# Graph attention with residual norm: x of all groups but the first transposed by VectorE in 32x32 blocks

### What is the reference?

```python
# x: (128, 128, 768) f32, adj: (128, 128, 128) f32, Wq/Wk/Wv: (768, 768), 12 heads of 64
q = split_heads(x @ Wq + bq); k = split_heads(x @ Wk + bk); v = split_heads(x @ Wv + bv)
scores = einsum('bhqd,bhkd->bhqk', q, k) / sqrt(64) + beta * adj[:, None]
scores = where(adj[:, None] > 0, scores, -9e15)
out = einsum('bhqk,bhkd->bhqd', softmax(scores), v)     # heads put side by side again
result = layernorm(x + out, axis=-1)
```

### Which lines change?

x of every group but the first is loaded by four DMAs in rows of 32 floats (128 bytes), which put each 32x32 block of the matrix at the place that it has in the transpose; VectorE then turns the inside of the blocks, 128x512 at a time, into a new buffer. ScalarE rounds and VectorE takes the remainder from that buffer in six chunks of 128x512, instead of eight tiles of 128x384 from PSUM. TensorE no longer touches x of these groups, and its wait at a group's start is for the last remainder. The load of x waits for the last block transpose instead of for TensorE's last transpose; VectorE's small constants come after the first tile of v in the sixth stage. Group 0 is done as before.

```diff
@@ -73,15 +74,13 @@
 
 
     V_TILES = [[(0, 0), (1, 0)], [(2, 0)], [(3, 0)], [(0, 1)], [(1, 1)], [(2, 1), (3, 1)]]
-    X_TILES = [[], [], [], [(0, 0), (0, 1), (1, 0)], [(1, 1), (2, 0), (2, 1)], [(3, 0), (3, 1)]]
-    V_AT, X_AT, Q_AT, K_AT = {}, {}, [], []
+    X_TURNS = [[], [], [0, 1], [2, 3], [4, 5], []]
+    X_CHUNKS = [[], [], [], [0, 1], [2, 3], [4, 5]]
+    V_AT, Q_AT, K_AT = {}, [], []
     at = 0
     for hp in range(PAIRS):
         for tile in V_TILES[hp]:
             V_AT[tile] = at
-            at += 1
-        for tile in X_TILES[hp]:
-            X_AT[tile] = at
             at += 1
         Q_AT.append(at)
         K_AT.append(at + 1)
@@ -104,24 +103,24 @@
 
     START = Group(0, 0, 0)
     END = Group(GROUPS - 1, 0, 1)
-
-    def nth(i, k):
-
-        return k - sum(x < k for x in X_AT.values()) if i is END else k
+    BLOCK = 32
 
     def tiles(i, k, more=0):
 
-        return i.count(TILES, FIRST_TILES + nth(i, k) + 1 + more)
+        return i.count(TILES, FIRST_TILES + k + 1 + more)
 
     def v_nth(i, tile):
         return i.count(2 * GB, list(V_AT).index(tile) + 1)
 
-    def x_nth(i, tile):
-        return i.count(2 * GB, FIRST_X.index(tile) + 1)
+    def x_nth(i, c):
+
+        return i.count(C, c + 1 - C)
 
     out_g = out.rearrange("(n g) r d -> n r g d", g=GB)
     x_g = x.rearrange("(n g) r d -> n r g d", g=GB)
     adj_g = adj.rearrange("(n g) r k -> n r g k", g=GB)
+
+    x_blocks = x.rearrange("(n g) r d -> n (g r) d", g=GB).rearrange("n (i a) (c j b) -> n j a c i b", a=BLOCK, j=4, b=BLOCK)
 
     ctx = ExitStack()
     with ctx:
@@ -157,6 +156,8 @@
         w_hi = sb("w_hi", [P, C, 3 * D], F16)
         w_lo = sb("w_lo", [P, C, 3 * D], F16)
         x_in = sb("x_in", [P, GB, D])
+        x_mixed = x_in[:, :, :].rearrange("p g d -> p (g d)").rearrange("p (c r) -> p c r", r=ROWS)
+        x_turned = sb("x_turned", [P, C, ROWS])
         xT_even = sb("xT_even", [P, 2, C, ROWS], F16)
         y_even = sb("y_even", [P, GB, D])
         xT = [xT_even[:, :, :, :], xT_odd]
@@ -244,6 +245,9 @@
         x_step = sem("x_step")
         x_spread = sem("x_spread")
         x_hi_ready = sem("x_hi_ready")
+        x_is_turned = sem("x_is_turned")
+        x_rounded = sem("x_rounded")
+        x_split = sem("x_split")
         const_step = sem("const_step")
         closed_ready = sem("closed_ready")
         mask_ready = sem("mask_ready")
@@ -318,7 +322,7 @@
             return None if first else (i.before(), hp - stages + PAIRS)
 
         def ps_of(i, k):
-            return proj_ps[nth(i, k) % BANKS]
+            return proj_ps[k % BANKS]
 
         def loop(engine, end):
             return nc.Fori(1, end, 2, engines=[engine.engine], hint_back_edge=True)
@@ -343,10 +347,16 @@
                 wait_alone(sp, mask_ready, i.count(1, 1))
                 sp.dma_start(adj_in[:, :, :], adj_g[i.next().index()]).then_inc(adj_loaded, 16)
 
-            def load_x(i):
-
-                wait_alone(sp, proj_ready, tiles(i, X_AT[FIRST_X[-1]]))
-                sp.dma_start(x_in[:, :, :], x_g[i.next().next().index()]).then_inc(x_loaded, 16)
+            def load_x(n):
+                for j in range(4):
+                    at = slice(j * BLOCK, (j + 1) * BLOCK)
+                    sp.dma_start(x_mixed[at, :, :].rearrange("a c (i b) -> a c i b", b=BLOCK),
+                                 x_blocks[n, j]).then_inc(x_loaded, 16)
+
+            def load_next_x(i):
+
+                wait_alone(sp, x_is_turned, x_nth(i.next(), C - 1))
+                load_x(i.next().next().index())
 
             def store_y(i):
                 wait_alone(sp, normed, i.count(1, 1))
@@ -366,7 +376,7 @@
                 if not first:
                     store_y(i.before())
                 if far and not last:
-                    load_x(i)
+                    load_next_x(i)
                 if not last:
                     load_y(i, first)
 
@@ -381,7 +391,7 @@
                     sp.dma_start(adj_in[:, :, :], adj_g[0]).then_inc(adj_loaded, 16)
                     sp.dma_start(y[0], x_g[0]).then_inc(y_loaded, 16)
             sp.wait_ge(proj_ready, FIRST_TILES)
-            sp.dma_start(x_in[:, :, :], x_g[1]).then_inc(x_loaded, 16)
+            load_x(1)
             group(START, first=True)
             with loop(sp, GROUPS - 3) as i:
                 group(Group(i, 0, 1))
@@ -543,19 +553,13 @@
                     if first:
                         pe.wait_ge(proj_free, FIRST_TILES)
                     else:
-                        pe.wait_ge(proj_free, tiles(i.before(), X_AT[FIRST_X[-1]]))
+                        pe.wait_ge(x_split, x_nth(i, C - 1))
                 for tile in V_TILES[hp]:
                     project_v(i, tile, first)
                 if hp == 1 and first:
                     pe.wait_ge(w_step, OTHERS_SCALED - 3)
                     pe.matmul(attn_ps[:, :2 * P], ones_b[:, :], diag[:, 0:2, :].rearrange("p a b -> p (a b)"),
                               start=True, stop=True).then_inc(w_spread, 1)
-                if not last:
-                    for tile in X_TILES[hp]:
-                        if X_AT[tile] == min(X_AT.values()):
-                            pe.wait_ge(x_loaded, i.count(16, 16))
-                        pe.wait_ge(proj_free, tiles(i, X_AT[tile], -BANKS))
-                        transpose_x(ps_of(i, X_AT[tile]), *tile)
                 if summed:
                     transpose_probs(*summed, 0)
                 project(i, hp, 0, first)
@@ -625,10 +629,18 @@
                                ps_of(i, k)[:, :VH].rearrange("p (h d) -> p h d", d=HD),
                                ACT.Copy, scale=DOWN).then_inc(v_hi_ready, 1)
 
-            def x_rounded(ready, i, tile, ps):
-                if tile == FIRST_X[0]:
+            def x_chunk_rounded(i, c):
+                if c == 0:
                     act.wait_ge(x_step, i.count(X_STEPS, X_STEPS))
-                act.wait_ge(proj_ready, ready)
+                act.wait_ge(x_is_turned, x_nth(i, c))
+                act.activation(xT[i.parity][:, 0, c, :], x_turned[:, c, :], ACT.Copy,
+                               scale=x_scale[:, 0:1]).then_inc(x_rounded, 1)
+
+            def first_x_rounded(n, tile):
+                i, ps = START, proj_ps[n % BANKS]
+                if n == 0:
+                    act.wait_ge(x_step, X_STEPS)
+                act.wait_ge(proj_ready, n + 1)
                 g, x_half = tile
                 chunks = slice(x_half * C // 2, (x_half + 1) * C // 2)
                 act.activation(xT[i.parity][:, 0, chunks, g * N:(g + 1) * N],
@@ -667,8 +679,8 @@
 
                     act.wait_ge(w_split, C + 8)
                 if not last:
-                    for tile in X_TILES[hp]:
-                        x_rounded(tiles(i, X_AT[tile]), i.next(), tile, ps_of(i, X_AT[tile]))
+                    for c in X_CHUNKS[hp]:
+                        x_chunk_rounded(i.next(), c)
                 if summed:
                     pT_hi_of(*summed, 1)
                 qk_rounded(i, hp, 0)
@@ -688,7 +700,7 @@
 
             act.wait_ge(pool_set, 2)
             for n, tile in enumerate(FIRST_X):
-                x_rounded(n + 1, START, tile, proj_ps[n % BANKS])
+                first_x_rounded(n, tile)
             for n in range(C):
                 round_piece(W_V, n)
             round_piece(W_Q, 0)
@@ -741,8 +753,19 @@
                 dve.wait_ge(x_step, i.count(X_STEPS, 9))
                 dve.tensor_scalar(x_scale[:, :], x_inv[:, :], TOP, None, ALU.mult).then_inc(x_step, 1)
 
-            def x_rest(i, tile, ps):
-                dve.wait_ge(x_hi_ready, x_nth(i, tile))
+            def turn_x(i, c):
+
+                since(dve, x_split, x_nth(i, c) - C)
+                dve.transpose(x_turned[:, c, :], x_mixed[:, c, :]).then_inc(x_is_turned, 1)
+
+            def x_chunk_rest(i, c):
+                dve.wait_ge(x_rounded, x_nth(i, c))
+                dve.scalar_tensor_tensor(xT[i.parity][:, 1, c, :], x_turned[:, c, :], x_scale[:, 0:1],
+                                         xT[i.parity][:, 0, c, :], ALU.mult, ALU.subtract).then_inc(x_split, 1)
+
+            def first_x_rest(n, tile):
+                i, ps = START, proj_ps[n % BANKS]
+                dve.wait_ge(x_hi_ready, n + 1)
                 g, x_half = tile
                 chunks = slice(x_half * C // 2, (x_half + 1) * C // 2)
                 rows = slice(g * N, (g + 1) * N)
@@ -951,7 +974,7 @@
                 if hp == 0 and not first:
                     y_stats(i.before(), 0)
                 if hp == 1 and not last:
-                    dve.wait_ge(x_loaded, i.count(16, 16))
+                    dve.wait_ge(x_loaded, i.count(64, 64))
                     x_tops(i.next(), range(2))
                 if hp == 4 and not first:
                     layernorm(i.before(), range(GB // 2))
@@ -959,6 +982,8 @@
                     layernorm(i.before(), range(GB // 2, GB)).then_inc(normed, 1)
                 for tile in V_TILES[hp]:
```

(13 more changed lines are left out.)

### What does the profiler show before the change?

The page is one execution under the profiler, slowest core; times in us unless marked ns, Lnnn a source line. Parts: engine busy times, 40 slices in busy tenths (PEclk is TensorE's granted clock), DMA queues, the critical chain, the costliest instruction groups (busy, mean ns, idle before and its releaser), DMA issues.

```text
span 2882.0 us, 63950 instructions
## 1 busy us (share of the span) xinstructions
PE 2822.4 (98%) x23075; PEld 1654.1 (57%) x23075; DVE 2022.6 (70%) x6531; ACT 1284.7 (45%) x2931; POOL 984.1 (34%) x911
## 2 busy tenths in 40 slices
PE   5999999999999999999999999999999999999997
PEld 2555555555555555555555555555555555555554
DVE  7777676767776776776677767667667777677765
ACT  2444444444444444444444444444444444444443
POOL 1333332333333333333333333333333333333332
PEclk9999999999999999999999999999999999999998
DMA  5110111101111101111011111011110111110111
GB/s 177 49 41 31 71 70 71 67 11 65 70 71 70 51 21 70 71 70 67 16 59 71 70 71 57 15 71 70 71 67 23 53 70 71 70 63 9 71 45 45
DMA packets 78401, 171.06 MB, mean 59 GB/s; under 512 B 2512, under 2 KB 28112, under 8 KB 78096
## 3 DMA queue, kind: packets, MB, share of 16 engines
q1 hardware_dynamic: 77920, 166.47, 16.0%
q0 software_dynamic: 176, 0.40, 0.1%
HBM read 116.53 MB, written 50.33 MB: 58 GB/s over the span
## 4 chain that ended last, share of the span: by engine, by line
PE 96%; DVE 2%; ACT 1%; issue 0%; DMA 0%; POOL 0%; SPq 0%; DVEq 0%; POOLq 0%; ACTq 0%
PE proj_ps L467 18%; PE proj_ps L468 17%; PE proj_ps L469 17%; PE proj_ps L485 9%; PE proj_ps L486 9%; PE proj_ps L487 9%; PE pT_ps L515 6%; PE score_ps L500 5%; PE proj_ps L508 3%; PE attn_ps L535 2%; PE attn_ps L537 2%; PE attn_ps L536 2%; DVE w_lo L715 0%; DVE w_max L710 0%; DMA x_in<-in_x_dram 0%
## 5 line engine op out<-in xcount | busy, mean ns | idle before, releaser
L642 ACT ACTIVATE w_raw<-w_raw,negmax 128x128 f32<-128x128 f32 x1536 | 490.6, 390 | 245.6 <-DVE negmax L904 243.3
L648 ACT ACTIVATE w_raw<-pT_ps 128x512 f16<-128x512 f32 x384 | 229.2, 597 | 748.6 <-PE pT_ps L515 748.6
L409 POOL TENSOR_TENSOR k_lo<-qk,k_hi 128x512 f16<-128x512 f32 x192 | 245.9, 1281 | 728.6 <-ACT k_hi L617 728.6
L904 DVE CUSTOM_DVE_ANT_0 w_raw<-score_ps,mask,s_back 128x128 f32<-128x128 f32 x1536 | 446.7, 347 | 43.7 <-PE score_ps L500 41.8
L467 PE MATMUL proj_ps<-xT_even,w_hi 128*128 128x512 f16 x1152 | 438.8, 381 | 7.9 <-DVE w_lo L715 6.0
L468 PE MATMUL proj_ps<-xT_even,w_hi 128*128 128x512 f16 x1152 | 437.9, 380 | 0.0
L467 PE MATMUL proj_ps<-w_raw,w_hi 128*128 128x512 f16 x1152 | 437.9, 380 | 0.0
L469 PE MATMUL proj_ps<-xT_even,w_lo 128*128 128x512 f16 x1152 | 437.7, 380 | 0.0
L468 PE MATMUL proj_ps<-w_raw,w_hi 128*128 128x512 f16 x1152 | 436.9, 379 | 0.0
L469 PE MATMUL proj_ps<-w_raw,w_lo 128*128 128x512 f16 x1152 | 436.9, 379 | 0.0
L887 DVE SCALAR_TENSOR_TENSOR v_lo<-proj_ps,v_hi 128x384 f16<-128x384 f32 x256 | 142.6, 557 | 338.8 <-ACT v_hi L624 338.7
(11 more groups left out here) (116 smaller groups left out, 5559.0 us busy)
## 6 DMA issues: line engine op xcount, KB each, us to landing
x_in<-in_x_dram SPq DMA_DIRECT2D x31, 1536.0 KB, 7.0
y_even<-in_x_dram SPq DMA_DIRECT2D x16, 1536.0 KB, 9.5
w_raw<-in_x_dram SPq DMA_DIRECT2D x16, 1536.0 KB, 9.5
out_dram<-y_even SPq DMA_DIRECT2D x16, 1536.0 KB, 5.7
out_dram<-w_raw SPq DMA_DIRECT2D x15, 1536.0 KB, 5.7
adj_in<-in_adj_dram SPq DMA_DIRECT2D x32, 256.0 KB, 2.8
w_raw<-in_L_gnn_Wv_dram SPq DMA_DIRECT2D x6, 384.0 KB, 10.8
w_raw<-in_L_gnn_Wq_dram SPq DMA_DIRECT2D x6, 384.0 KB, 7.6
```

The lines of the kernel that those rows point to most:

```text
L409: pool.tensor_tensor(lo[:, hp % 2, :], qk32[:, is_k, :], hi[:, hp % 2, :], ALU.subtract).then_inc(qk_ready, 1)
L642: done = act.activation(probs[:, half, g, :], probs[:, half, g, :], ACT.Exp, bias=negmax[:, at:at + 1], scale=-1.0)
L648: act.activation(pT_hi[:, half, :, :], pT_ps[:, :].rearrange("p (g n) -> p g n", n=N), ACT.Copy, scale=P_SCALE).then_inc(pT_rounded, 1)
L904: done = dve.tensor_tensor_reduce(probs[:, half, g, :], score_ps[half][:, rows], mask[:, i.parity, g, :], s_back[:, i.parity:i.parity + 1] ...
```

### How fast was the old version?

| | before |
|---|---|
| time, median of 3 runs | 2884.59 us (2883.55 to 2884.81) |
| profiled execution: time / span | 2883.77 / 2882.0 us |
| busy over the span: PE / DVE / ACT / POOL | 2822.4 (98%) / 2022.6 (70%) / 1284.7 (45%) / 984.1 (34%) us |
| busy in one group, 1000 to 1089 us: PE / DVE / ACT / POOL | 88.87 / 61.91 / 40.12 / 30.55 us |
| granted TensorE clock there | 1.00 |
| chain of waits, share of the span | PE 96%, DVE 2%, ACT 1% |
| of it, transposes of x on TensorE (L508) | 3% |
| DMA queue of SyncE, whole run | 77920 packets, 166.47 MB, 16.0% of 16 engines |
| x of one group (1536 KB), from issue to landing | 7.0 us |

### What was expected?

The prediction took TensorE to set the time, with the chain of waits on it for 96% of the span. From 2884.6 us it took 81 us of transposes off and added 4 us for VectorE: 2808 us, range 2797 to 2845.

### Did it help?

New time over old: 0.9697, so faster.

The changed kernel takes 2795.88 us (median of 4 runs, 2795.44 to 2796.52), the kernel before 2884.7 us on the same chip (2883.55 to 2885.37): 88.8 us less, ratio 0.9697 with a 95% interval of 0.9685 to 0.9709.

A forecast was written before the change was run, and what follows sets the result against it.

The forecast's parts named there:

- the prediction's 81 us: TensorE, 31 groups: 24 float32 transposes of x removed at 108 ns each, 2.6 us per group, all on the path.
- The allowance of 4 us for VectorE's additions: Over the run, for VectorE's remainders and block transposes standing ahead of q and k evictions: 4 us added.
- VectorE's 65 to 68 us: VectorE's predicted work per group after the change, up from 62 us, said to fit in about 86 us.
- a budget of 29 us: Load of x: two stages of 14.8 us from issue in the sixth stage to first read in the next group's second.
- The strongest case against: Load of x at 0.06 us per 128-byte row: 46 us, VectorE waits 17 us in 30 groups, about 3310 us; slower: 0.17.

### Why was the prediction right in direction and main cause, and what its argument lacked?

**The main cause.** TensorE set the time, and the change took 744 float32 transposes of x from it without leaving it anything to wait for. With as many transposes put back on it in the changed kernel, outside the banks of the projections, the time was 2877.2 us: 81 us above the 2795.9 us of the changed kernel, and 80.8 us, 108.6 ns each, above the 2796.4 us that it took in a later set of runs with x loaded in long rows. The prediction had taken 81 us for them, from one timeline in which six transposes took 0.65 us. That step was right within what one set of runs differs from the next.

**Why it could be cashed: x also left the banks.** The prediction took for granted that time taken off a busy TensorE is time gained. The kernel before shows TensorE nearly without a gap (busy in 965.8 of 966.7 us over eleven groups), and that hid a dependence. TensorE writes its products in turn into four banks of PSUM, its output memory. In the fourth and fifth stage of a group the turns went to a tile of v, three tiles of x, then q: q's projection came four tiles after a v tile and so into the same bank, which ScalarE and VectorE had to read out first. The x tiles, 0.98 us of transposes, covered just that. With only the turns of the banks put back as they were, the changed kernel took 2861.6 us: 65 us lost in 64 stops of TensorE, 0.86 us of waiting and 0.14 us of added busy time each. So the removed work alone, on the old turns, would have given 2883 - 2862 = 21 us of the 87. The change gave it all because x no longer takes turns and q's bank is now that of a tile of the stage before. This was the missing step of the argument; the prediction's 81 us came true only because the change did both, and that was luck. One more run points the same way but is weaker: with two thirds of the transposes left out of the kernel before, banks untouched, the time rose by 23 us to 2906.4, which is 77 us above 2883.0 less 496 x 108.6 ns. Of these, 28 us are waits of q for v's bank, but 34 us are gaps in TensorE's issue that have another, unknown cause.

**The allowance of 4 us for VectorE's additions was not needed.** It was rightly sized in work: predicted 3 to 6 us more per group, measured 61.9 to 64.9 us, the block transpose at 678 ns within the 0.55 to 1.1 us given for it. None of it shows: TensorE had no wait in the middle groups. But the edge is near. With every block transpose done three times, 7.3 us more VectorE busy time per group, the time rose by 131 us, 4.2 us per group: the work stands ahead of the remainder that the attention sum waits for, and TensorE stopped for it 97 times, 120 us in all, though VectorE had been idle for some 20 us per group. That VectorE's 65 to 68 us fit into a group of about 86 us was therefore not the right test; the room within a stage is. How much of it is left was not measured.

**The load was hidden, with more room than predicted.** The prediction priced a 128-byte row at the 30 ns of the 512-byte rows of the weights and the adjacency, 23 us for x, in a budget of 29 us: "just fits". The budget was right (issue at 968.0, first reader at 997.0 us). Two queue totals had given the 30 ns; what it counted as long rows held some packets of under 512 bytes too, but the price was about right: in the changed kernel the adjacency's packets, nearly all of 512 bytes, took 0.439 x 16 x 2 us / 528 = 27 ns each (queue of SyncE, 989.5 to 991.5 us: packets, MB, share of 16 engines).

```profile
q1 hardware_dynamic: 528, 0.26, 43.9%
```

The mis-sized term is the row of 128 bytes: it took 13.1 ns, half of that, and the transfer about 12 us, from 972 to 984. In rows of 3 KB the time was the same (2796.4 us), and in rows of 64 bytes too (2796.3 us), with x landing at about 989 us. The Trainium skill, in "DMA: Bandwidth & Descriptors", section "Specifications", puts the smallest transfer for line rate at 512 bytes. The traces agree that rows under it lose rate: by the same four DMAs and with full engines, x moved at 216 GB/s in rows of 3 KB, at 163 in rows of 128 bytes and at 89 to 96 in rows of 64 bytes. The larger loss came with the four DMAs over 32 partitions each: one DMA over 128 partitions had moved the rows of 3 KB at 411 GB/s. The strongest case against, 46 us of load and 3310 us in all, needed a row over four times as dear as it was. Whether such a load would have cost 17 us per group was not tried.

**The sum.** Predicted 2808 us, with 81 us taken off and 4 allowed; measured 2795.9, 1 us under the range that was given (2797 to 2845). Of the 12 us between forecast and measurement, 4 are the allowance and 6 are a gain that no term held: with the transposes put back the kernel still took 6 us less than the one before. TensorE was idle for 54.7 us there and for 59.6 in the kernel before, and the lists of its waits name most of the difference: 2.6 us of small issue gaps and 1.9 us of q waiting for v's bank are listed for the kernel before only. The rest, 2 us, is as small as the difference between sets of runs (the kernel before: 2884.7, then 2883.0 and 2883.3 us).

**Why on VectorE at all.** The Trainium skill, in "VectorE: DVE Perf Modes", section "The three transpose paths", says that VectorE's transpose gives only independent 32x32 blocks. The change works with that: the DMA puts the blocks at their places, and VectorE turns them, at 0.68 us per 128x512.

**What stays open.** The run with two thirds of the transposes left out had 14 gaps of up to 2.7 us in TensorE's issue, 33.8 us in all, once per turn of its loop; the kernels before and after have none over 0.4 us in their middle groups. What opened them was not found. Nor was it found why four DMAs over 32 partitions move x at half the rate of one over 128.

### What carries over to other kernels?

Before counting work taken off a busy engine as gained, ask what that work covers: list who had the buffer last that the next operation writes, how long its reading takes, and how much of what is removed lies between. Taking a user out of a rotation of buffers can be worth nearly as much as its cycles (here 65 us beside 81). For work moved to a half-idle engine, compare it with the slack of the stage ahead of the result that is waited for, not with the idle time of the whole period; and a load of very short rows costs no time as long as its landing, counted by rows, comes before its first reader.

### What was not expected of the hardware?

- With the engines full, a 128-byte row of x took 13.1 ns of a DMA engine (163 GB/s in all) and a 64-byte row 10.9 ns (89 to 96 GB/s), so from 128 down to 64 bytes the price goes mainly by the row. With x in 64-byte rows the queue took 3,306 engine-us more for 380,928 rows more.
- Four DMAs over 32 partitions each moved rows of 3 KB at 216 GB/s, one DMA over 128 partitions at 411, both with full engines; the queue's share over the run was 20.7% against 16.0%.
- SyncE needed 10.4 us to issue the four DMAs of short rows, against 3.6 us for four of long rows and 18.4 us for eight of 64-byte rows (its timelines at about 967 us).
- A stop of TensorE costs more than its wait: 9.1 us of busy time more over 64 stops, 0.14 us each, and 15.7 us more over 97 stops with the block transposes done three times (2754.9 against 2739.2 us), 0.16 us each.
- With two thirds of x's transposes left out of the kernel before, TensorE's issue had 14 gaps of up to 2.7 us, 33.8 us in all, at the loop's turn. The changed kernel, with none of them left after the first group, had no such gap in its middle groups.
